# Attention scores in eight tiles of 32 rows by 64 columns, with one score buffer in four half-filled banks

## The chip, the cores and the metric

The kernel runs on one core of a Trainium2 chip. The core has a matmul engine (TensorE, PE in the rows; its weight loads stand apart as PEld), VectorE (DVE), ScalarE (ACT), GpSimd (POOL) and SyncE (SP), which issues most transfers. The metric is the device time of one execution in microseconds. The granted clock in the rows (PEclk) is the share of TensorE's full 2.4 GHz that it was given; at 0.5 it ran at 1.2 GHz.

## What is computed

A decoder layer in float32 on 64 sequences of 64 tokens with 128 features: causal self-attention, cross-attention to a 96-wide context with a small feed-forward, and a block with rotary causal attention and a mixture of eight experts of which each token takes two. All three attentions have 16 heads of 8 features.

```python
x = x + _L0_attn_ref(_layernorm(x), ...)             # causal, 16 heads of 8
x = x + _L0_xattn_ref(_layernorm(x), ctx_768, ...)   # cross, no mask; then relu MLP
x = x + _L0_ffn_ref(_layernorm(x), ...)              # rotary causal, then 8 experts, top 2
...
scores = jnp.einsum('bhqd,bhkd->bhqk', q, k)
scores = jnp.where(causal[None, None], scores, -jnp.inf)
attn = jax.nn.softmax(scores, axis=-1)
out = jnp.einsum('bhqk,bhkd->bhqd', attn, v)
```

## The kernel before

The 4096 tokens lie in 8 tiles of 512 (eight sequences each). Tile and attention (SELF, CROSS, ROTARY; S, C, R below) make 24 jobs, which run in one order on all engines: S0 S1 S2 S3 C0 S4 C1 S5 C2 S6 C3 R0 S7 C4 R1 C5 R2 C6 R3 C7 R4 R5 R6 R7. Behind the jobs come the routing of the tokens, the experts in 72 blocks of 128 rows, and the weighted sum.

A job has four pairs (p = 0 to 3) of two sequences, 128 queries. For a pair, PE makes the scores of all heads (`scores`, L992 to L1013): with a mask, four bf16 products of an identity with the mask rows (L1001) start the banks, and four float32 matmuls (L1011) add the scores. The keys are spread block-diagonally: a row is a feature d of a head, and the tile `kbd` holds for each of eight slots k the 512 keys, zero except in the rows of the heads in slot k. A matmul takes 64 rows (eight heads of eight features, g = 0 or 1) by 64 queries (sequence b = 0 or 1) and streams 8 x 64 = 512 columns; g and b make four tiles of the array. Each float32 matmul shows as two instructions. The results fill two whole banks, and there are two such buffers, `ps_s[0]` and `ps_s[1]`, taken in turn by p.

DVE then takes the maximum of each row and head (`shift_scores`, L1194), subtracts it (L1198, `shifted`) and counts the semaphore `centered`. PE transposes `shifted` (L1023) into a ring of four other banks, ACT writes the exponentials (L1074), PE multiplies them with the values (`attend`, L1039), DVE divides (L1207, L1209). The scores of pair number `pair` wait for `centered >= pair - 1` (L996): the buffer was last read by the pair two before.

What stands where on each engine is written out in `walk` (L167) and in the table `STEPS` (L127), which puts projections, transposes, normalisations of jobs one or two away at eight places in a job (two for each p). On PE the order around the scores is: scores of p + 1; steps of place 0; attend of p - 1; transposes of p; steps of place 1. In p = 3, scores (n+1, 0) stand behind the transposes and before the steps of place 1; then p = 0 of the next job begins with scores (n+1, 1). Between these two PE has only the steps of p = 3, place 1: "xT" (four transposes) when job n + 2 is CROSS, and "hT" (four transposes) when job n - 1 is ROTARY. DVE takes `shift_scores` and the division in the same order, with the normalisation statistics ("st", L1217, L1222) behind the division in p = 0, place 1.

The queries are copied by ACT to `qT`, the keys to `kS`; SP sends the keys of job n + 2 to `kbd` in eight transfers (`spread_keys`, L835 to L848). At the start PE also makes products of weights (`setup_first`, `setup_rotated`, L888 to L909) in the second score buffer. The experts use the four score banks as `g_bank` and `u_bank` (L561, L562).

Of the kernel before, what the change touches and what calls it, by code (L numbers as in the profile page):

```python
# [29 lines left out]
P = 128  # L30
# [19 lines left out]

HALF = HEADS // 2
BANKS = 4

# [11 lines left out]
def slot_row(c):  # L65

    h, d = divmod(c, D)
    return h // HALF * SEQ + d * HALF + h % HALF


def by_slot(w):

    return w.rearrange("p (g k d) -> p g d k", g=2, d=D)


def in_slots(w):

    return w.rearrange("p (g d k) -> p g d k", g=2, d=D)


def constants():

    c = np.zeros((P, C_ALL), np.float32)
    c[:, C_ID:C_ID + P] = np.eye(P)
    half = D // 2
    for o in range(P):
        d = o % D
        if d < half:
            c[slot_row(o + half), C_ROT + slot_row(o)] = -1.0
        else:  # L90
# [5 lines left out]
    c[:, C_COS:C_COS + SEQ] = np.tile(np.repeat(np.cos(emb).T, HALF, axis=0), (2, 1))  # L96
    c[:, C_SIN:C_SIN + SEQ] = np.tile(np.repeat(np.sin(emb).T, HALF, axis=0), (2, 1))
# [144 lines left out]
def _build(nc, ctx, a, out):  # L242
# [317 lines left out]

    g_bank = [ps_s[0][:].rearrange("p h k -> p (h k)")[:, 512 * r:512 * r + HIDDEN] for r in range(2)]  # L561
    u_bank = [ps_s[1][:].rearrange("p h k -> p (h k)")[:, 512 * r:512 * r + HIDDEN] for r in range(2)]  # L562
    h_bank = [ring[2 + r][:, 0:HIDDEN] for r in range(2)]
# [236 lines left out]
    def _(sp):  # L800
# [34 lines left out]
        def spread_keys(n):  # L835
# [48 lines left out]
    def _(pe):  # L884
        mm = nc.tensor.matmul
        setup = ps_s[1][:].rearrange("p h k -> p (h k)").rearrange("p (k c) -> p k c", c=P)

# [104 lines left out]
        def scores(n, p):  # L992

            pair, r, half = n * SUB + p, n % 2, p % 2
            causal = KIND_OF[n] != CROSS
            wait(pe, centered, pair - 1)  # L996
            tiles = [(g, b, slice(SEQ * g, SEQ * g + SEQ), slice(SEQ * b, SEQ * b + SEQ))
                     for g in range(2) for b in range(2)]
            if causal:
                for g, b, half_rows, rows in tiles:  # L1000
                    mm(ps_s[half][rows, HALF * g:HALF * g + HALF, :], identb[half_rows, half_rows],  # L1001
                       maskb[half_rows, :].unsqueeze(1).broadcast_to([SEQ, HALF, SEQ]), start=True, stop=False)
            if p == 0:
                pe.wait_ge(kbd_loaded[r], 16 * HALF * (n // 2 + 1))
# [61 lines left out]
    def _(act):  # L1066
# [44 lines left out]
        def use(name, n):  # L1111
# [11 lines left out]
            if name == "k":  # L1123
                wait(act, kbd_loaded[r], 16 * HALF * (n // 2))
            act.wait_ge(ring_filled, u.filled())
# [34 lines left out]
        act.wait_ge(setup_filled, 1)  # L1160
        given = ps_s[1][:].rearrange("p h k -> p (h k)")[:, 0:4 * P].rearrange("p (k c) -> p k c", c=P)
        for k in range(2):
# [4 lines left out]
        act.wait_ge(weights_loaded, 16 * N_LOADS)  # L1167
        turned = ps_s[1][:].rearrange("p h k -> p (h k)")[:, 0:2 * P].rearrange("p (k c) -> p k c", c=P)
        act.wait_ge(setup_filled, 2)
        nc.scalar.activation(bias_qk[:], ps_s[1][:, 4, 0:2], ACT.Copy)  # L1170
        nc.scalar.activation(w_turned[:], turned, ACT.Copy).then_inc(setup_drained, 1)
# [16 lines left out]
    def _(dve):  # L1188
        V = nc.vector

        def shift_scores(n, p):
            pair = n * SUB + p
            dve.wait_ge(scores_ready, pair + 1)
            V.reduce_max(rmax[p % 2][:], ps_s[p % 2][:], AX.X).then_inc(rmax_ready, 1)  # L1194
            if pair >= 2:
                dve.wait_ge(ring_filled, used("tr", *divmod(pair - 2, SUB), 1).filled())
            dve.wait_ge(rmax_ready, pair + 1)
            V.tensor_tensor(shifted[p % 2][:], ps_s[p % 2][:],  # L1198
                            rmax[p % 2][:].unsqueeze(2).broadcast_to([P, HEADS, SEQ]), ALU.subtract)\
             .then_inc(centered, 1)  # L1200
# [72 lines left out]

        V.memset(kbd[0][:, 0:HALF // 2, :], 0.0).then_inc(keys_cleared[0], 1)
        dve.wait_ge(small_ready, 1)
# [28 lines left out]
    def _(pool):  # L1304
# [50 lines left out]
        def use(name, n):  # L1355
# [12 lines left out]
            elif name in ("qr", "kr"):  # L1368
                u = used(name, n)
                pool.wait_ge(ring_drained[u.bank], u.drained())  # L1370
                if name == "kr":
                    wait(pool, kbd_loaded[r], 16 * HALF * (n // 2))
                    G.tensor_tensor(kS[r][:], rope[:, 2, :], rope[:, 3, :], ALU.add).then_inc(k_rotated, 1)
# [22 lines left out]
        pool.wait_ge(pool_const, 1)  # L1396
        G.memset(kbd[0][:, HALF // 2:, :], 0.0).then_inc(keys_cleared[0], 1)
        steps(first)
# [29 lines left out]
```

## Time and profile before

| | us |
|---|---|
| median of 3 runs | 876.6 (873.65 to 879.79) |
| the profiled execution | 877.41 |
| its span, first to last instruction | 875.6 |
| PE busy in it | 714.8 |
| DVE busy | 506.0 |
| ACT busy | 369.9 |
| POOL busy | 273.5 |

The mean granted clock of the profiled execution is 0.928. The profile gives for each engine the time in which it executed something; a timeline row gives start, length, engine, line, operation, output and inputs, count, and in brackets the idle time before it with what ended it. Ends of matmuls are modelled, so a row of matmuls reaches a little over the start of the next.

### The profile page before, as it was taken

How to read it: one execution, taken by the hardware profiler on the slowest of the kernel's cores; microseconds unless marked ns; L12 is line 12 of the kernel's file. 1: busy time of each engine (PE TensorE's matmuls, PEld its weight loads, DVE VectorE, ACT ScalarE, POOL GpSimd, SP SyncE). 2: the span in 40 equal slices, each digit the busy share in tenths (PEclk: the TensorE clock that was granted, in tenths of full speed). 3: DMA queues.
4: the chain of work that ended last, by engine and by line, in shares of the span. 5: the costliest groups of instructions: out<-in, count | busy, mean ns of one | idle time of the engine just before them, and what ended most of it. 6: DMA issues, size and time to landing. Idle time of an engine off the chain costs nothing.

```text
span 875.6 us, 19982 instructions
## 1 busy us (share of the span) xinstructions
PE 714.8 (82%) x7456; PEld 477.9 (55%) x7457; DVE 506.0 (58%) x1134; ACT 369.9 (42%) x834; POOL 273.5 (31%) x393
## 2 busy tenths in 40 slices
PE   4999999999998999999978899413987888778870
PEld 2566657665666556566655566312655555555550
DVE  4577766666666657666663767393434333344336
ACT  4445554545454453635354334331433333333334
POOL 5001111011113213122122412155555555555530
PEclk9899999999998999999997999655999999999985
DMA  7007000010010100101000011003111111111108
GB/s 189 19 23 232 13 15 22 14 28 9 16 30 4 46 13 22 38 23 37 14 15 23 14 38 39 35 2 117 40 43 37 39 39 39 39 36 36 39 28 288
DMA packets 36799, 39.30 MB, mean 45 GB/s; under 512 B 11824, under 2 KB 26992, under 8 KB 36592
## 3 DMA queue, kind: packets, MB, share of 16 engines
q1 hardware_dynamic: 32112, 28.74, 10.8%
q0 software_dynamic: 4608, 9.45, 3.8%
q8 instruction: 56, 0.92, 0.5%
q14 instruction: 23, 0.19, 0.1%
HBM read 20.86 MB, written 11.01 MB: 36 GB/s over the span
## 4 chain that ended last, share of the span: by engine, by line
PE 52%; DVE 17%; issue 10%; POOL 7%; ACT 6%; another core or an unknown queue 6%; DMA 2%; SPq 1%; DVEq 0%; POOLq 0%; ACTq 0%
PE ps_s L657 7%; PE ring L1039 7%; PE ring L1023 7%; PE ps_s L1011 6%; PE ring L989 5%; DVE rmax L1194 5%; PE ring L673 5%; DVE shifted L1198 4%; PE ring L665 3%; PE ring L913 3%; POOL room L589 2%; PE ring L976 2%; PE ps_s L1001 2%; PE ring L922 2%
## 5 line engine op out<-in xcount | busy, mean ns | idle before, releaser
L1194 DVE TENSOR_REDUCE rmax<-ps_s 128x16 f32<-128x1024 f32 x96 | 116.9, 1217 | 78.7 <-PE ps_s L1011 78.7
L1074 ACT ACTIVATE probsT<-ring 128x512 f32<-128x512 f32 x192 | 104.1, 590 | 132.4 <-PE ring L1023 132.3
L1039 PEld LDWEIGHTS ring<-vbd,probsT 128*64 128x64 f32 x3072 | 99.7, 140 | 53.9 <-issue 35.9
L1198 DVE TENSOR_TENSOR shifted<-ps_s,rmax 128x1024 f32<-128x1024 f32 x96 | 117.6, 1225 | 9.8
L740 DVE SCALAR_TENSOR_TENSOR room<-room,ps_s 128x384 f32<-128x384 f32 x72 | 39.8, 553 | 140.5 <-ACT room L713 105.9
L1039 PE MATMUL ring<-vbd,probsT 128*64 128x18 f32 x3072 | 108.8, 214 | 4.7 <-DVE att L1209 2.1
L657 PE MATMUL ps_s<-w_exp,room 128*128 x288 | 108.4, 500 | 0.5 <-ACT room L707 0.5
L1023 PE MATMUL ring<-const,shifted 128*128 128x128 f32 x768 | 108.4, 286 | 0.0
L1011 PE MATMUL ps_s<-room,qT 64*64 64x512 f32 x768 | 100.8, 606 | 0.0
L610 POOL DMA_INDIRECT y_dram<-room,scatter_rows x72 | 71.1, 987 | 86.6 <-DVE room L749 75.9
L673 PEld LDWEIGHTS ring<-w_exp,room 128*128 128x128 f32 x432 | 56.5, 193 | 63.2 <-issue 57.3
L673 PE MATMUL ring<-w_exp,room 128*128 x432 | 65.0, 287 | 31.6 <-DVE room L749 19.6
L1023 PEld LDWEIGHTS ring<-const,shifted 128*128 128x128 f32 x768 | 85.2, 144 | 3.4 <-issue 0.5
L604 POOL DMA_INDIRECT room<-hn_dram,gather_rows x72 | 70.0, 972 | 29.2 <-issue 21.0
L1318 POOL TENSOR_TENSOR pt<-mv,small 128x4 f32<-128x4 f32 x24 | 4.8, 202 | 232.0 <-DVE mv L1222 232.0
L726 ACT ACTIVATE room<-ring 128x384 f32<-128x384 f32 x72 | 35.3, 490 | 83.7 <-PE ring L665 59.9
L713 ACT ACTIVATE room<-ps_s 128x384 f32<-128x384 f32 x72 | 35.6, 494 | 70.4 <-PE ps_s L657 36.7
L657 PEld LDWEIGHTS ps_s<-w_exp,room 128*128 128x128 f32 x288 | 50.3, 195 | 21.7 <-issue 2.7
L1207 DVE RECIPROCAL rden<-ring 128x16 f32<-128x16 f32 x96 | 24.1, 252 | 39.4 <-PE ring L1039 39.3
L665 PE MATMUL ring<-const,room 128*128 128x128 f32 x216 | 37.5, 283 | 11.5 <-issue 8.5
L743 DVE TENSOR_TENSOR room<-room,ps_s 128x384 f32<-128x384 f32 x72 | 39.9, 554 | 7.4
L989 PE MATMUL ring<-xT,w_f 128*128 128x512 f32 x64 | 39.8, 719 | 3.1 <-DVE att L1209 3.1
(175 smaller groups left out, 959.1 us busy)
## 6 DMA issues: line engine op xcount, KB each, us to landing
room<-kS SPq DMA_DIRECT2D x192, 32.0 KB, 1.9
room<-y_dram SPq DMA_DIRECT2D x16, 256.0 KB, 6.0
room<-in_x SPq DMA_DIRECT2D x8, 256.0 KB, 4.5
hn_dram<-hn SPq DMA_DIRECT2D x8, 256.0 KB, 2.3
base_dram<-base SPq DMA_DIRECT2D x8, 256.0 KB, 2.4
room<-base_dram SPq DMA_DIRECT2D x1, 2048.0 KB
out<-room SPq DMA_DIRECT2D x8, 256.0 KB, 4.6
cin<-in_ctx SPq DMA_DIRECT2D x8, 192.0 KB, 3.1
```

The source lines that it names most:

```text
L604: G.indirect_dma_start(out=xb[r], out_offset=None, in_=hn_rows, in_offset=bass.IndirectOffsetOnAxis(ap=column(gather_rows, i, c), axis=0))\
L610: G.indirect_dma_start(out=y_dram, in_=yb[r], in_offset=None, out_offset=bass.IndirectOffsetOnAxis(ap=column(scatter_rows, i, c), axis=0))\
L657: last = mm(bank[r], xbT[r], weights(e, column, HIDDEN), start=True, stop=True)
L665: last = nc.tensor.transpose(h_bank[r][:, k * P:(k + 1) * P], hh[r][:, k * P:(k + 1) * P], ident)
L673: last = mm(y_bank, hbT[r][:, k * P:(k + 1) * P], weights(e, W_DOWN + k * E, E), start=(k == 0), stop=(k == HC - 1))
L989: last = mm(ps_g[:], w, (cT if kind == CROSS and name == "k" else xT)[:], start=True, stop=True)
L1011: last = mm(ps_s[half][rows, HALF * g:HALF * g + HALF, :], qT[r][half_rows, tok:tok + SEQ], kbd[r][half_rows, :, tok:tok + SEQ], start=not ...
L1023: last = nc.tensor.transpose(ring[u.bank][:, k * P:(k + 1) * P], flat[:, c:c + P], ident)
L1039: last = mm(ring[u.bank][rows, c:c + 2 * (D + 1)], probsT[p % 2][:, k, rows], vbd[r][:, at:at + 2 * (D + 1)], start=True, stop=True)
L1074: nc.scalar.activation(probsT[p % 2][:, 4 * g:4 * g + 4, :], ring[u.bank][:].rearrange("p (k c) -> p k c", c=P), ACT.Exp, scale=SCALE)\
L1194: V.reduce_max(rmax[p % 2][:], ps_s[p % 2][:], AX.X).then_inc(rmax_ready, 1)
L1198: V.tensor_tensor(shifted[p % 2][:], ps_s[p % 2][:], rmax[p % 2][:].unsqueeze(2).broadcast_to([P, HEADS, SEQ]), ALU.subtract)\
```

## The change

The 16 heads are laid out in four groups (`GROUPS`) of four slots (`SLOTS`) with 32 rows (`ROWS`) each, where there were two groups of eight slots with 64 rows. Weights, rotary tables and the key tile follow this layout; `kbd` has four slots of 512 keys, so a job's keys take four transfers of 32 rows where there were eight of 16, and the clearing of `kbd` at the start covers half as much. The scores of a pair are eight matmuls of 32 rows by 64 queries with 4 x 64 = 256 columns. Group g writes the first 256 columns of bank g, so one pair's scores lie in all four banks, and there is one buffer: the scores of a pair wait for `centered >= pair`, the subtraction of the pair just before. The mask takes eight products of 256 columns, still in tiles of 64 rows. DVE's two instructions read the four pieces of 256 columns. `setup_rotated`, whose bank is now part of the one buffer, stands before scores (0, 0).

```diff
 HALF = HEADS // 2
+SLOTS = 4
+GROUPS = HEADS // SLOTS
+ROWS = P // GROUPS
...
-    return h // HALF * SEQ + d * HALF + h % HALF
+    return h // SLOTS * ROWS + d * SLOTS + h % SLOTS
...
-    kbd = [room[r][:, 0:HALF * TILE].rearrange("p (h t) -> p h t", h=HALF) for r in range(2)]
+    kbd = [room[r][:, 0:SLOTS * TILE].rearrange("p (h t) -> p h t", h=SLOTS) for r in range(2)]
...
-    ps_s = [ctx.enter_context(nc.psum_tensor(f"ps_s{r}", [P, HEADS, SEQ], F32)) for r in range(2)]
+    banks = ctx.enter_context(nc.psum_tensor("ps_s", [P, GROUPS, 512], F32))
+    ps_s = banks[:, :, 0:SLOTS * SEQ].rearrange("p g (k s) -> p g k s", k=SLOTS)
...
-            for k in range(HALF):
-                sp.dma_start(kbd[r][k:P:HALF, k, :], kS[r][k:P:HALF, :]).then_inc(kbd_loaded[r], 16)
+            for k in range(SLOTS):
+                sp.dma_start(kbd[r][k:P:SLOTS, k, :], kS[r][k:P:SLOTS, :]).then_inc(kbd_loaded[r], 16)
...
-            wait(pe, centered, pair - 1)
-            tiles = [(g, b, slice(SEQ * g, SEQ * g + SEQ), slice(SEQ * b, SEQ * b + SEQ))
-                     for g in range(2) for b in range(2)]
+            wait(pe, centered, pair)
             if causal:
-                for g, b, half_rows, rows in tiles:
-                    mm(ps_s[half][rows, HALF * g:HALF * g + HALF, :], identb[half_rows, half_rows],
-                       maskb[half_rows, :].unsqueeze(1).broadcast_to([SEQ, HALF, SEQ]), start=True, stop=False)
+                for j in range(GROUPS // 2):
+                    for q in range(2):
+                        for b in range(2):
+                            g, rows, half_rows = 2 * q + j, slice(SEQ * b, SEQ * b + SEQ), slice(SEQ * q, SEQ * q + SEQ)
+                            mm(ps_s[rows, g], identb[half_rows, half_rows],
+                               maskb[half_rows, :].unsqueeze(1).broadcast_to([SEQ, SLOTS, SEQ]), start=True, stop=False)
...
-            for g, b, half_rows, rows in tiles:
+            for b in range(2):
                 tok = (2 * p + b) * SEQ
-                last = mm(ps_s[half][rows, HALF * g:HALF * g + HALF, :], qT[r][half_rows, tok:tok + SEQ],
-                          kbd[r][half_rows, :, tok:tok + SEQ], start=not causal, stop=True)
+                for g in range(GROUPS):
+                    some = slice(ROWS * g, ROWS * g + ROWS)
+                    last = mm(ps_s[SEQ * b:SEQ * b + SEQ, g], qT[r][some, tok:tok + SEQ], kbd[r][some, :, tok:tok + SEQ],
+                              start=not causal, stop=True)
...
+        setup_rotated()
         scores(0, 0)
-        setup_rotated()
...
-            V.reduce_max(rmax[p % 2][:], ps_s[p % 2][:], AX.X).then_inc(rmax_ready, 1)
+            V.reduce_max(rmax[p % 2][:].rearrange("p (g k) -> p g k", g=GROUPS), ps_s, AX.X).then_inc(rmax_ready, 1)
```

Below stands PE's order at the boundary from the first job to the second, before the change: the last transposes of job S0 (`shifted`), mask and scores (1,0) in buffer `ps_s0`, mask and scores (1,1) in buffer `ps_s1`, the query projection (L989), and the attention of the last pair of S0.

```order
L1023 MATMUL ring0<-const,shifted1 128x128 x3
L1001 MATMUL ps_s0<-maskb,identb 64x512 [waits centered]
L1001 MATMUL ps_s0<-maskb,identb 64x512 x3
L1011 MATMUL ps_s0<-room1,qT1 64x512 [waits ring_drained2,kbd_loaded1]
L1011 MATMUL ps_s0<-room1,qT1 64x512 x3
L1001 MATMUL ps_s1<-maskb,identb 64x512 [waits centered]
L1001 MATMUL ps_s1<-maskb,identb 64x512 x3
L1011 MATMUL ps_s1<-room1,qT1 64x512 x4
L989 MATMUL ring1<-xT,w_a 128x512 [waits ring_drained1]
L1039 MATMUL ring2<-vbd0,probsT1 64x18 [waits ring_drained2,ring_drained0,ring_drained3]
```

The same place with the change (the lines have moved: L1023 is L1030, L1001 is L1006, L1011 is L1018, L989 is L993, L1039 is L1046):

```order
L1030 MATMUL ring0<-const,shifted1 128x128 x3
L1006 MATMUL ps_s<-maskb,identb 64x256 [waits centered]
L1006 MATMUL ps_s<-maskb,identb 64x256 x7
L1018 MATMUL ps_s<-room1,qT1 64x256 [waits ring_drained2,kbd_loaded1]
L1018 MATMUL ps_s<-room1,qT1 64x256 x7
L1006 MATMUL ps_s<-maskb,identb 64x256 [waits centered]
L1006 MATMUL ps_s<-maskb,identb 64x256 x7
L1018 MATMUL ps_s<-room1,qT1 64x256 x8
L993 MATMUL ring1<-xT,w_a 128x512 [waits ring_drained1]
L1046 MATMUL ring2<-vbd0,probsT1 64x18 [waits ring_drained2,ring_drained0,ring_drained3]
```

Nothing has changed places here; both groups of scores now go to the one buffer, in twice as many matmuls of half the length, and the second wait on `centered` is for the pair directly before.

PE's order at the start, before the change: mask and scores (0,0), the setup products (L901 to L906), mask and scores (0,1).

```order
L989 MATMUL ring<-xT,w_a 128x512
L1001 MATMUL ps_s<-maskb,identb 64x512 x4
L1011 MATMUL ps_s<-room,qT 64x512 x4
L901 MATMUL ps_s<-const,w_f 128x128 x2
L902 MATMUL ps_s<-cols,ident_slots 128x2
L906 MATMUL ps_s<-const,w_turned 128x128 x2
L1001 MATMUL ps_s<-maskb,identb 64x512 x4
L1011 MATMUL ps_s<-room,qT 64x512 x4
```

And with the change (L901, L902 and L906 are L905, L906 and L910):

```order
L993 MATMUL ring<-xT,w_a 128x512
L905 MATMUL ps_s<-const,w_f 128x128 x2
L906 MATMUL ps_s<-cols,ident_slots 128x2
L910 MATMUL ps_s<-const,w_turned 128x128 x2
L1006 MATMUL ps_s<-maskb,identb 64x256 x8
L1018 MATMUL ps_s<-room,qT 64x256 x8
L1006 MATMUL ps_s<-maskb,identb 64x256 x8
L1018 MATMUL ps_s<-room,qT 64x256 x8
```

The three setup rows have moved ahead of the first mask and scores.

## Rows read from the trace of the kernel before

**Rows 1.** The page, busy us (share of the span) and instructions of each engine.
```profile
PE 714.8 (82%) x7456; PEld 477.9 (55%) x7457; DVE 506.0 (58%) x1134; ACT 369.9 (42%) x834; POOL 273.5 (31%) x393
```

**Rows 2.** Busy time by stretch, attention: length, PE, PEld, DVE, ACT, POOL, PEclk, DMA.
```profile
23.50:548.50 525.00, 489.96 (x6301) 324.07 (x6300) 349.21 (x676) 251.45 (x495) 100.70 (x187) 0.97 0.11 32
```

**Rows 3.** Groups by line: busy us, mean ns of one, idle before, releaser.
```profile
L1198 DVE TENSOR_TENSOR shifted<-ps_s,rmax 128x1024 f32<-128x1024 f32 x96 | 117.6, 1225 | 9.8
L1194 DVE TENSOR_REDUCE rmax<-ps_s 128x16 f32<-128x1024 f32 x96 | 116.9, 1217 | 78.7 <-PE ps_s L1011 78.7
...
L1011 PE MATMUL ps_s<-room,qT 64*64 64x512 f32 x768 | 100.8, 606 | 0.0
```

**Rows 4.** Timeline, boundary S0 to S1: start, us, engine, line, operation, count.
```profile
43.70 1.03 PE L1011 MATMUL ps_s<-room,qT 64*64 64x512 f32 x8
...
44.56 0.39 PE L1001 MATMUL ps_s<-maskb,identb 64*64 64x512 bf16 x4
...
44.80 1.23 DVE L1194 TENSOR_REDUCE rmax<-ps_s 128x16 f32<-128x1024 f32 x1 [1.68 <-PE ps_s L1011]
...
46.13 1.23 DVE L1198 TENSOR_TENSOR shifted<-ps_s,rmax 128x1024 f32<-128x1024 f32 x1
```

**Rows 5.** Timeline, boundary C2 to S6, with "xT" between the scores.
```profile
196.41 0.66 PE L913 MATMUL ring<-const,xh 128*128 128x128 f32 x4
...
197.00 0.41 PE L1001 MATMUL ps_s<-maskb,identb 64*64 64x512 bf16 x4
...
197.89 1.23 DVE L1198 TENSOR_TENSOR shifted<-ps_s,rmax 128x1024 f32<-128x1024 f32 x1
```

**Rows 6.** Timeline, where values on PE (L922) wait for DVE's division.
```profile
344.42 0.29 DVE L1209 TENSOR_TENSOR att<-ring,rden 128x128 f32<-128x128 f32 x1
...
344.86 1.15 PE L922 MATMUL ring<-w_f,xT 128*64 128x64 f32 x32 [1.20 <-DVE att L1209]
```

**Rows 7.** Timeline of PE, one masked pair; the second row is the window to 203.0.
```profile
202.40 0.41 PE L1001 MATMUL ps_s<-maskb,identb 64*64 64x512 bf16 x4
202.64 0.60 PE L1011 MATMUL ps_s<-room,qT 64*64 64x512 f32 x4
...
202.64 1.03 PE L1011 MATMUL ps_s<-room,qT 64*64 64x512 f32 x8
203.60 0.33 PE L913 MATMUL ring<-const,att 128*128 128x128 f32 x1
```

**Rows 8.** Timeline of PE at the start: first mask, setup, second mask.
```profile
23.58 0.64 PE L1001 MATMUL ps_s<-maskb,identb 64*64 64x512 bf16 x4
...
25.86 0.69 PE L901 MATMUL ps_s<-const,w_f 128*128 128x128 f32 x2
...
28.45 0.41 PE L1001 MATMUL ps_s<-maskb,identb 64*64 64x512 bf16 x4 [0.47 <-ACT w_f L1173]
```

**Rows 9.** PE's waits: us in total, times, longest.
```profile
PE ring L913 <- ACT probsT L1074: 12.2, 6, 2.8
...
PE ring L972 <- ACT probsT L1074: 2.5, 1, 2.5
PE ring L913 <- ACT fres L1089: 2.4, 1, 2.4
```

**Rows 10.** Busy time by stretch, the 7 us after a pause (PEclk third from the end).
```profile
211.35:218.35 7.00, 7.00 (x94) 5.57 (x95) 2.62 (x5) 3.05 (x6) 0.00 (x0) 1.00 0.01 2
275.81:282.81 7.00, 7.00 (x48) 5.28 (x48) 1.87 (x4) 3.87 (x9) 1.74 (x2) 0.53 0.00 0
...
369.97:376.97 7.00, 7.00 (x63) 6.00 (x64) 1.35 (x4) 3.16 (x6) 0.00 (x0) 0.76 0.01 4
...
444.09:451.09 7.00, 7.00 (x80) 4.63 (x80) 1.93 (x4) 4.45 (x10) 0.27 (x2) 0.76 0.01 2
472.33:479.33 7.00, 7.00 (x49) 5.09 (x50) 0.64 (x3) 4.43 (x8) 0.00 (x0) 0.59 0.00 0
501.95:508.95 7.00, 7.00 (x96) 5.09 (x100) 2.50 (x7) 5.19 (x12) 1.51 (x2) 1.00 0.01 4
```

More of the change, by code:

```diff
@@ L67, in slot_row @@
     h, d = divmod(c, D)
-    return h // HALF * SEQ + d * HALF + h % HALF
+    return h // SLOTS * ROWS + d * SLOTS + h % SLOTS
 def by_slot(w):
-    return w.rearrange("p (g k d) -> p g d k", g=2, d=D)
+    return w.rearrange("p (g k d) -> p g d k", g=GROUPS, d=D)
 def in_slots(w):
-    return w.rearrange("p (g d k) -> p g d k", g=2, d=D)
+    return w.rearrange("p (g d k) -> p g d k", g=GROUPS, d=D)
 def constants():
@@ L95, in constants @@
     emb = np.concatenate([freqs, freqs], axis=-1)
-    c[:, C_COS:C_COS + SEQ] = np.tile(np.repeat(np.cos(emb).T, HALF, axis=0), (2, 1))
-    c[:, C_SIN:C_SIN + SEQ] = np.tile(np.repeat(np.sin(emb).T, HALF, axis=0), (2, 1))
+    c[:, C_COS:C_COS + SEQ] = np.tile(np.repeat(np.cos(emb).T, SLOTS, axis=0), (GROUPS, 1))
+    c[:, C_SIN:C_SIN + SEQ] = np.tile(np.repeat(np.sin(emb).T, SLOTS, axis=0), (GROUPS, 1))
     q, k = np.arange(P)[:, None] % SEQ, np.arange(SEQ)[None, :]
@@ L559, in there @@
         return not isinstance(i, int) or 0 <= i * UNROLL + c < BLOCKS
-    g_bank = [ps_s[0][:].rearrange("p h k -> p (h k)")[:, 512 * r:512 * r + HIDDEN] for r in range(2)]
-    u_bank = [ps_s[1][:].rearrange("p h k -> p (h k)")[:, 512 * r:512 * r + HIDDEN] for r in range(2)]
+    g_bank = [banks[:, r, 0:HIDDEN] for r in range(2)]
+    u_bank = [banks[:, 2 + r, 0:HIDDEN] for r in range(2)]
     h_bank = [ring[2 + r][:, 0:HIDDEN] for r in range(2)]
@@ L885, in _ @@
         mm = nc.tensor.matmul
-        setup = ps_s[1][:].rearrange("p h k -> p (h k)").rearrange("p (k c) -> p k c", c=P)
+        setup = banks[:, 2, :].rearrange("p (k c) -> p k c", c=P)
         def setup_first():
@@ L992, in scores @@
         def scores(n, p):
-            pair, r, half = n * SUB + p, n % 2, p % 2
+            pair, r = n * SUB + p, n % 2
             causal = KIND_OF[n] != CROSS
-            wait(pe, centered, pair - 1)
-            tiles = [(g, b, slice(SEQ * g, SEQ * g + SEQ), slice(SEQ * b, SEQ * b + SEQ))
-                     for g in range(2) for b in range(2)]
+            wait(pe, centered, pair)
             if causal:
-                for g, b, half_rows, rows in tiles:
-                    mm(ps_s[half][rows, HALF * g:HALF * g + HALF, :], identb[half_rows, half_rows],
-                       maskb[half_rows, :].unsqueeze(1).broadcast_to([SEQ, HALF, SEQ]), start=True, stop=False)
+                for j in range(GROUPS // 2):
[4 more added lines that the diff above has]
+                               maskb[half_rows, :].unsqueeze(1).broadcast_to([SEQ, SLOTS, SEQ]), start=True, stop=False)
             if p == 0:
-                pe.wait_ge(kbd_loaded[r], 16 * HALF * (n // 2 + 1))
+                pe.wait_ge(kbd_loaded[r], 16 * SLOTS * (n // 2 + 1))
                 if KIND_OF[n] == ROTARY:
@@ L1123, in use @@
             if name == "k":
-                wait(act, kbd_loaded[r], 16 * HALF * (n // 2))
+                wait(act, kbd_loaded[r], 16 * SLOTS * (n // 2))
             act.wait_ge(ring_filled, u.filled())
@@ L1160, in _ @@
         act.wait_ge(setup_filled, 1)
-        given = ps_s[1][:].rearrange("p h k -> p (h k)")[:, 0:4 * P].rearrange("p (k c) -> p k c", c=P)
+        given = banks[:, 2, :].rearrange("p (k c) -> p k c", c=P)
         for k in range(2):
@@ L1167, in _ @@
         act.wait_ge(weights_loaded, 16 * N_LOADS)
-        turned = ps_s[1][:].rearrange("p h k -> p (h k)")[:, 0:2 * P].rearrange("p (k c) -> p k c", c=P)
+        turned = banks[:, 2, 0:2 * P].rearrange("p (k c) -> p k c", c=P)
         act.wait_ge(setup_filled, 2)
-        nc.scalar.activation(bias_qk[:], ps_s[1][:, 4, 0:2], ACT.Copy)
+        nc.scalar.activation(bias_qk[:], banks[:, 2, 2 * P:2 * P + 2], ACT.Copy)
         nc.scalar.activation(w_turned[:], turned, ACT.Copy).then_inc(setup_drained, 1)
@@ L1197, in shift_scores @@
             dve.wait_ge(rmax_ready, pair + 1)
-            V.tensor_tensor(shifted[p % 2][:], ps_s[p % 2][:],
-                            rmax[p % 2][:].unsqueeze(2).broadcast_to([P, HEADS, SEQ]), ALU.subtract)\
+            V.tensor_tensor(shifted[p % 2][:].rearrange("p (g k) s -> p g k s", g=GROUPS), ps_s,
+                            rmax[p % 2][:].rearrange("p (g k) -> p g k", g=GROUPS).unsqueeze(3)
+                            .broadcast_to([P, GROUPS, SLOTS, SEQ]), ALU.subtract)\
              .then_inc(centered, 1)
@@ L1371, in use @@
                 if name == "kr":
-                    wait(pool, kbd_loaded[r], 16 * HALF * (n // 2))
+                    wait(pool, kbd_loaded[r], 16 * SLOTS * (n // 2))
                     G.tensor_tensor(kS[r][:], rope[:, 2, :], rope[:, 3, :], ALU.add).then_inc(k_rotated, 1)
@@ L1396, in _ @@
         pool.wait_ge(pool_const, 1)
-        G.memset(kbd[0][:, HALF // 2:, :], 0.0).then_inc(keys_cleared[0], 1)
+        G.memset(kbd[0][:, SLOTS // 2:, :], 0.0).then_inc(keys_cleared[0], 1)
         steps(first)
```

2 lines of the change are left out of this document (1 added, 1 removed).

## The prediction

> **What bounds the kernel now.** I read the page's busy line first, then busy time by stage, then the groups by line, then the timeline around the scores. TensorE (PE) has the largest share of the span [rows 1]. The stage that the change touches, the 24 attention jobs from the first scores to the last, takes 525 us, and PE is busy for 490 of them at a granted clock of 0.97; VectorE (DVE) for 349 [rows 2]. So PE's program order sets this stage, with 35 us of PE waits in it, and a microsecond taken from or put into PE's stream there is a microsecond of the run. The experts and the combination behind it use the same four banks in the same way before and after; I give them no change.
>
> Per pair of sequences DVE makes one maximum (1.22 us) and one subtraction (1.23 us) on the scores, 96 times each. The 96 groups of score matmuls had 0.0 us of idle time in front of them [rows 3]: they never wait for DVE or for keys. The timeline at a job boundary shows why they need not [rows 4]. PE makes scores (1,0) from 43.70 and goes on at 44.56 with the mask of scores (1,1), while DVE reads (1,0) from 44.80 and ends its subtraction at 46.13 + 1.23 = 47.36. PE is 47.36 - 44.56 = 2.80 us ahead of DVE, and only the second buffer allows that.
>
> **The wait that the change adds.** With one buffer the mask of (1,1) may start only when the subtraction of (1,0) has ended. What counts is PE's other work between two groups of scores. Between p = 0 and p = 1 the order has nothing, or one or two groups of four transposes: "xT" when the job after next is a CROSS job (8 of 23 boundaries), "hT" when the job before was ROTARY (6). From the list of jobs, 11 boundaries have neither, 10 have one, 2 have both. With one, PE is ahead by less: 197.89 + 1.23 - 197.00 = 2.12 us [rows 5]; with both I take 1.6 (a second group of transposes costs about what the first did, 0.6 or a bit less). At every other place attention, transposes and a projection lie between (about 3.5 us or more, against DVE's 2.6), so I expect no wait there beyond tenths.
>
> Both sides shift alike when the scores get shorter, so these leads become waits, plus the way from the end of DVE's instruction to PE's start. That I take from a place where PE waits for DVE: 344.42 + 0.29 = 344.71 to 344.86, 0.15 us [rows 6]. Sum: 11 x 2.80 + 10 x 2.12 + 2 x 1.6 + 23 x 0.15 = 30.8 + 21.2 + 3.2 + 3.5 = **58.7 us**. Queued behind the waiting mask on PE are the scores (1,1), the query projection, the attention of the last pair and the transposes of this one; DVE's next maximum, and through it the statistics that start the next normalisation, wait for them. DVE has no work that it could do earlier meanwhile: its next item is the maximum of (1,1).
>
> **What the change saves.** In a pair with a mask PE takes from 202.40 to 203.60, 1.20 us: mask 0.24, then two rounds of four overlapping matmuls (four stand within 0.60, all eight within 1.03, so a round is 0.43), then 0.10 until the next instruction of another tile shape [rows 7]. The new tiles have 256 columns, so a round is 0.21. If all eight of them overlap as the four do now, the scores cost 0.43 instead of 0.86. The mask stays at two rounds of half the length, 0.24, but it keeps 64-row tiles while the scores now have 32 rows: the 0.10 of a change of shape is paid once more. So a masked pair saves 0.43 - 0.10 = 0.33, an unmasked one 0.43: 64 x 0.33 + 32 x 0.43 = **35 us**. No row of this trace has a 32-row tile. The nearest rows show four tiles at once and no more; if only four of the new ones overlap, nothing is saved and the change of shape costs 64 x 0.10 = 6 us. I take the full overlap, since the four of today already differ in rows and in columns, and keep both ends, 35 saved and 6 lost. The Trainium skill, TensorEngine Tiling (Array Packing), section Available Configurations, lists 32x64 as eight independent tiles; by it the term is the 35 us, and no run shown here bears it out yet.
>
> DVE's two instructions read the same 1024 elements in four pieces; I leave their time, and 5% more on them would add about 23 x 0.13 = 3 us. The four transfers per job instead of eight, and the halved clearing of the key tiles, save nothing: the scores never waited for keys [rows 3].
>
> **The start.** The setup products share a bank with the scores, so they now come before scores (0,0). Today PE starts these at 23.58, the setup at 25.86, and the mask of (0,1) at 28.45 [rows 8]. The setup block is thus 2.6 us. Now: 23.58 + 2.6 of setup, 0.9 of mask and scores, 0.25 until DVE starts, 2.56 on DVE (44.80 to 47.36), 0.15 back: about 30.0, that is **1.5 us** late.
>
> **The clock.** PE now pauses 23 times for 1.6 to 2.9 us. In this stage it had eight pauses of 1.4 us and over, with 12.2 + 2.5 + 2.4 = 17.1 us in them [rows 9]. In the 7 us after each, the granted clock was 1.00 three times, 0.76 three times, 0.59 and 0.53 [rows 10] (six of the eight stand there; the other two read 1.00 and 0.76). So five of eight pauses were followed by time at 1.2 GHz, at a price of 7 x 0.24 = 1.7 us up to 7 x 0.47 = 3.3 us; over all eight, (3 x 1.7 + 2.9 + 3.3) / 8 = 1.4 us each. The new pauses are followed by dense work (scores and a 512-column projection), so I take the small price at the same rate: 23 x 5/8 x 1.7 = **24 us**, between 0 and 23 x 1.4 = 32.
>
> **Sum.** The profiled execution took 877.4 us (span 875.6 and 1.8 around it), 0.8 above the median of 876.6. 877.4 + 58.7 + 1.5 + 24 - 35 = 926.6, against the median 926: slower by about 5%.
>
> **The rivals.**
> The clock holds. Three of the eight pauses had no loss behind them, two of about 1.9 us and one of 2.6. Then 902. Against it: pauses of this length were mostly followed by a loss, and there are 23 of them.
> The small tiles don't overlap eightfold. With only four at once the 35 us become 6 lost: 877.4 + 58.7 + 1.5 + 24 + 6 = 968, at half the gain 947. For it speaks only that no row shows such a tile.
> The other side: the new waits replace old ones. PE has 35 us of waits in this stage, 17.1 of them in the eight long pauses, which wait for a normalisation on POOL and ScalarE (ACT). Were that chain not itself held up, PE's delay would be paid back there. If all 35 us went and the clock held, the time would be 902 - 35 = 867; it decides from 25 us paid back on (877). Against it: the chain begins with DVE's statistics behind the maximum of (n,1), which now starts later by the same wait.
> The buffer was never needed. TensorE: Matmul & The Clock Gate in the Trainium skill, section HAM oscillation, reports a kernel in which PSUM double-buffering gave no further gain. As a mechanism here: PE would find other work while DVE reads; with no wait and no pauses the time would be 877.4 + 1.5 - 35 = 844. The leads of 2.80 and 2.12 us [rows 4, 5] speak against it: PE takes its instructions in order, and the next one is the mask that needs the buffer.
>
> **How the numbers follow.** Forecast as summed, with its own range of 908 to 945 (clock loss 6 to 32, saved score time 24 to 35): 0.55. Clock holds: 0.18. Overlap missing or half: 0.18. Waits paid back: 0.06. Buffer not needed: 0.03. The range must leave out no more than 0.2: it drops the last two (0.09) and the upper part of the missing overlap (about 0.09), and runs from 896 to 960. About 1% is what a measurement of this kernel can tell from no change, so the marks are 868 and 885. Faster: the buffer rival and part of the paid-back one, 0.05. Same: the rest of that and a mix of a held clock with half of it paid back, 0.05. Slower: 0.90.
>
> **What would show it.** In the changed profile the mask or score matmul of (n+1,1) should wait for the subtraction at each of 23 boundaries, 2.9 us at the plain ones and 2.2 at those with one group of transposes, some 55 to 60 us in the view of waits; a sum under 35 would say that DVE or PE's order was read wrongly. All sixteen instructions of a group of scores should lie within about 0.6 us; 1.0 would mean that four tiles overlap, not eight. Maximum and subtraction should stay near 1.22 us. The granted clock of the attention stage should fall from 0.97 to about 0.93; at 0.97 the clock term was wrong. The first maximum should start near 27.3. The stage from the first to the last score should grow by about 50 us, and the stretch behind it by nothing; growth behind it would mean that a cause is missing here.

## The result and the profile after

Beside the kernel before on one chip, ten timed executions each, the changed kernel took 951.69 us (median; 947.53 to 960.19) against 873.28 (870.42 to 883.19): a ratio of 1.089, 95% interval 1.0837 to 1.0942. It is slower, by more than the forecast and inside its range. The profiled execution took 943.85 us, the shortest of the changed kernel's, so the two traces lie 66.4 us apart and the medians 78.4. The accounts below are of the traces. Ratios leave out executions that were disturbed, while medians and ranges keep them; it matters in one run below, the second one of the eight tiles in spread order, where three of six were left out.

The page of the changed kernel, span and busy us (share) by engine:

```profile
span 942.0 us, 21934 instructions
...
PE 732.9 (78%) x8480; PEld 506.9 (54%) x8481; DVE 506.1 (54%) x1134; ACT 371.1 (39%) x834; POOL 270.4 (29%) x393
```

PE is busy for 18 us more than in [rows 1], DVE as long as before. Next, busy time by stretch, from the mask of the second pair to the last scores, and from there to the end. Columns: stretch, length, PE, PEld, DVE, ACT, POOL, granted clock, DMA share, GB/s. First the kernel before:

```profile
28.45:540.73 512.28, 479.60 (x6162) 316.84 (x6162) 341.96 (x660) 246.09 (x482) 97.81 (x182) 0.97 0.10 31
...
540.73:875.60 334.87, 220.69 (x1232) 153.90 (x1224) 151.57 (x447) 113.36 (x329) 163.63 (x186) 0.87 0.18 57
```

The changed kernel, between the same two events and behind them:

```profile
30.60:612.20 581.60, 496.03 (x7173) 341.54 (x7174) 345.66 (x659) 246.83 (x482) 97.81 (x182) 0.89 0.08 27
...
612.20:942.00 329.80, 223.01 (x1240) 158.12 (x1224) 152.00 (x447) 113.80 (x329) 163.12 (x186) 0.85 0.19 58
```

The second mask is 30.60 - 28.45 = 2.15 us late, the stage grows by 581.60 - 512.28 = 69.3 us, and the stretch behind it is 5.1 us shorter: together 66.4. PE's waits for the subtraction, of which [rows 3] had none (columns: us, times, longest):

```profile
PE ps_s L1006 <- DVE shifted L1205: 37.1, 18, 2.7
PE ps_s L1018 <- DVE shifted L1205: 21.9, 10, 2.7
```

PE's timeline at the boundary from S0 to S1, the place of [rows 4], and at a pair with a mask in full clock:

```profile
46.27 1.09 PE L1030 MATMUL ring<-const,shifted 128*128 128x128 f32 x8
47.29 0.41 PE L1006 MATMUL ps_s<-maskb,identb 64*64 64x256 bf16 x8
47.63 0.69 PE L1018 MATMUL ps_s<-room,qT 32*64 32x256 f32 x16
51.03 0.41 PE L1006 MATMUL ps_s<-maskb,identb 64*64 64x256 bf16 x8 [2.71 <-DVE shifted L1205]
51.38 0.69 PE L1018 MATMUL ps_s<-room,qT 32*64 32x256 f32 x16
51.99 1.13 PE L993 MATMUL ring<-xT,w_a 128*128 128x512 f32 x2
53.05 1.11 PE L1046 MATMUL ring<-vbd,probsT 128*64 128x18 f32 x32
54.09 1.09 PE L1030 MATMUL ring<-const,shifted 128*128 128x128 f32 x8
...
56.20 0.41 PE L1006 MATMUL ps_s<-maskb,identb 64*64 64x256 bf16 x8
56.54 0.69 PE L1018 MATMUL ps_s<-room,qT 32*64 32x256 f32 x16
57.16 0.65 PE L917 MATMUL ring<-const,att 128*128 128x128 f32 x4
```

The wait of 2.71 us stands where [rows 4] had the next mask 0.86 us behind the start of the scores. The scores of 16 instructions lie in 0.69 us: eight tiles do overlap. At the boundary from S5 to C2 the same projection, attention and transposes behind the same wait look like this:

```profile
205.95 0.83 PE L1018 MATMUL ps_s<-room,qT 32*64 32x256 f32 x16 [2.72 <-DVE shifted L1205]
206.71 2.08 PE L993 MATMUL ring<-xT,w_a 128*128 128x512 f32 x2
...
208.72 1.90 PE L1046 MATMUL ring<-vbd,probsT 128*64 128x18 f32 x32
...
210.55 1.97 PE L1030 MATMUL ring<-const,shifted 128*128 128x128 f32 x8
```

The projection takes 2.08 us instead of 1.13, attention and transposes 1.90 and 1.97 instead of 1.11 and 1.09: this is the 1.2 GHz level, right behind a pause of 2.72 us.

DVE's two instructions, from the page's groups by line, cost what they did in [rows 3]:

```profile
L1201 DVE TENSOR_REDUCE rmax<-ps_s 128x16 f32<-128x1024 f32 x96 | 117.2, 1221 | 109.9 <-PE ps_s L1018 109.8
...
L1205 DVE TENSOR_TENSOR shifted<-ps_s,rmax 128x1024 f32<-128x1024 f32 x96 | 117.6, 1225 | 9.9
```

**The account.** Of the 59.0 us of waits one of 2.65 stands ahead of the second mask and is part of the start; 56.4 remain in the stage. The scores save about 26 us (worked out further down). 69.3 - 56.4 + 26 = 39 us are left for the clock, net of what other waits gave back. The rows of the stage give that part too. PE's idle time there, length less busy time, was 512.28 - 479.60 = 32.7 us before and is 581.60 - 496.03 = 85.6, or 29.2 without the 56.4: the old waits shrank by 3.5 us. And PE is busy for 496.03 us with work that would take 479.60 - 26 at the old clock, about 43 more. The granted clock agrees: time lost to the lower level is (1 - granted clock) x length, 0.11 x 581.6 = 64 us after and 0.03 x 512.3 = 15 before, 49 more, with 3 us of rounding on each; part of it falls into the waits, where it costs nothing.

### The profile page after: what moved, and what is told of

Read it like the earlier page. It is cut to its first block, busy times and chain, and to the rows that moved or that the text cites. A ratio compares the mean times of both kernels' runs of the same rounds, so it can differ in the third digit from the quotient of the medians.

```text
span 942.0 us, 21934 instructions
## 1 busy us (share of the span) xinstructions
PE 732.9 (78%) x8480; PEld 506.9 (54%) x8481; DVE 506.1 (54%) x1134; ACT 371.1 (39%) x834; POOL 270.4 (29%) x393
## 4 chain that ended last, share of the span: by engine, by line
PE 57%; DVE 16%; issue 8%; POOL 6%; ACT 6%; another core or an unknown queue 4%; DMA 2%; SPq 1%; DVEq 0%; POOLq 0%; ACTq 0%
PE ring L1030 8%; PE ring L1046 8%; PE ps_s L661 8%; PE ring L993 7%; PE ps_s L1018 6%; DVE shifted L1205 5%; DVE rmax L1201 5%; PE ring L677 5%; PE ring L669 3%; PE ring L917 3%; PE ring L926 2%; PE ps_s L1006 2%; POOL room L593 2%; PE ring L980 2%
## 5 line engine op out<-in xcount | busy, mean ns | idle before, releaser
L1046 PEld LDWEIGHTS ring<-vbd,probsT 128*64 128x64 f32 x3072 | 105.9, 147 | 59.5 <-issue 44.6
L1046 PE MATMUL ring<-vbd,probsT 128*64 128x18 f32 x3072 | 115.1, 219 | 5.0 <-DVE att L1217 2.6
L1030 PE MATMUL ring<-const,shifted 128*128 128x128 f32 x768 | 115.6, 298 | 0.3 <-DVE att L1217 0.3
L661 PE MATMUL ps_s<-w_exp,room 128*128 x288 | 112.1, 514 | 0.5 <-ACT room L711 0.5
L1030 PEld LDWEIGHTS ring<-const,shifted 128*128 128x128 f32 x768 | 91.2, 151 | 4.4 <-issue 1.5
L1018 PE MATMUL ps_s<-room,qT 32*64 32x256 f32 x1536 | 73.9, 444 | 21.9 <-DVE shifted L1205 21.9
L1006 PE MATMUL ps_s<-maskb,identb 64*64 64x256 bf16 x512 | 28.2, 298 | 37.6 <-DVE shifted L1205 37.1
L1275 DVE TENSOR_TENSOR room<-ring,const 128x512 f32<-128x512 f32 x32 | 22.1, 691 | 53.3 <-PE ring L993 53.2
L1018 PEld LDWEIGHTS ps_s<-room,qT 32*64 32x64 f32 x1536 | 23.9, 140 | 48.5 <-DVE shifted L1205 27.0
L993 PE MATMUL ring<-xT,w_f 128*128 128x512 f32 x64 | 47.3, 840 | 2.7 <-DVE att L1217 2.7
```

What stands on the lines that cost most here:

```text
L661: last = mm(bank[r], xbT[r], weights(e, column, HIDDEN), start=True, stop=True)
L993: last = mm(ps_g[:], w, (cT if kind == CROSS and name == "k" else xT)[:], start=True, stop=True)
L1006: mm(ps_s[rows, g], identb[half_rows, half_rows], maskb[half_rows, :].unsqueeze(1).broadcast_to([SEQ, SLOTS, SEQ]), start=True, stop=False)
L1018: last = mm(ps_s[SEQ * b:SEQ * b + SEQ, g], qT[r][some, tok:tok + SEQ], kbd[r][some, :, tok:tok + SEQ], start=not causal, stop=True)
L1030: last = nc.tensor.transpose(ring[u.bank][:, k * P:(k + 1) * P], flat[:, c:c + P], ident)
L1046: last = mm(ring[u.bank][rows, c:c + 2 * (D + 1)], probsT[p % 2][:, k, rows], vbd[r][:, at:at + 2 * (D + 1)], start=True, stop=True)
```

## The experiments

Each ran beside the kernel before on its chip, and ratios are to that. For all of them the stage is read between the same two events, from the second pair's mask to the last scores.

### The wait without the tiles

The kernel before, with its two buffers and 64-row tiles, made to wait as with one buffer.

```diff
-            wait(pe, centered, pair - 1)
+            wait(pe, centered, pair)
```

> The kernel before with one edit: the scores wait for the subtraction of the pair directly before (centered >= pair), though the two buffers stay. Tiles, order and transfers are those of before. Theory (waits, and the clock that falls because of them): 873 + 11 x 2.80 + 10 x 2.12 + 2 x 1.6 + 23 x 0.06 = 930 by the waits alone, and about 40 more by the clock, so 960 to 980, with a granted clock of the attention stage near 0.88 instead of 0.96. Rival (what the change costs beyond its waits comes from the 32-row tiles): 925 to 935 and a clock that stays at 0.95 or more.

Measured: 944.33 us (941.41 to 948.88) against 866.95 (861.22 to 874.86), ratio 1.0853 (1.0785 to 1.0922). PE's waits for the subtraction (us, times, longest):

```profile
PE ps_s L1001 <- DVE shifted L1198: 34.0, 17, 2.7
PE ps_s L1011 <- DVE shifted L1198: 21.9, 11, 2.7
```

The stage of the same kernel, busy time by stretch:

```profile
29.13:624.73 595.60, 515.33 (x6162) 335.57 (x6162) 345.64 (x659) 246.64 (x482) 97.79 (x182) 0.91 0.09 27
```

The time lies between the two expectations. Waits of 55.9 us make the stage 83.3 us longer: 27 us beyond the waits, while the granted clock falls from 0.97 to 0.91. The clock itself costs more than these 27: PE is busy for 515.33 us with the work that took 479.60, 36 more, and its other idle time fell from 32.7 to 595.60 - 515.33 - 55.9 = 24.4, so 8 us of old waits were paid back. So the wait with its clock makes the whole slowdown; the tiles, put on top of it (1.0853 to 1.089), give nothing that the intervals can tell, although 26 us of matmul time fell away.

### Useless work in the pauses

The changed kernel, with products that nobody reads in front of the wait at the boundaries. The wait ends when it did; only PE is not idle.

```diff
+            if p == 1 and n > 0:
+                ...
+                for k in range((5, 4, 2)[between]):
+                    mm(ring[u.bank][:, 0:256], ident, w_given[:, 0:2, :].rearrange("p k c -> p (k c)"),
+                       start=True, stop=True)
             wait(pe, centered, pair)
```

> The changed kernel; at each of the 23 boundaries PE makes five, four or two extra products of 128x128 by 256 columns (about 0.43 us each, nobody reads them) between the two groups of scores, into the ring bank that PE overwrites next, so that it works where it would wait. The wait itself is as long as before. Theory (the pauses lower the clock): the clock of the attention stage returns to 0.95 or more, and the time falls by 30 to 45 us to 907 to 922, although PE does more work. Rival (the clock doesn't depend on the pauses, or costs nothing): 950 to 956.

Measured: 902.79 us (900.27 to 905.81), ratio 1.0377 (1.0318 to 1.0437), 4 us under the first theory's range. (That range went out from 873 us for the kernel before, which took 866.95 on this chip; by the ratio it is 906, 1 us under.) PE's timeline at the boundary of S0 and S1:

```profile
47.65 0.69 PE L1026 MATMUL ps_s<-room,qT 32*64 32x256 f32 x16
48.27 2.43 PE L1006 MATMUL ring<-w_given,const 128*128 128x256 f32 x10
51.05 0.41 PE L1014 MATMUL ps_s<-maskb,identb 64*64 64x256 bf16 x8 [0.36 <-DVE shifted L1213]
```

Its stage, busy time by stretch:

```profile
30.52:581.46 550.94, 506.54 (x7372) 362.04 (x7372) 344.63 (x659) 246.68 (x482) 97.85 (x182) 0.96 0.09 29
```

The mask comes at 51.05, as in the changed kernel (51.03): nothing was released earlier, and PE does more. Yet the stage is 30.7 us shorter than the changed kernel's 581.60, and the ratio falls from 1.089 to 1.038. This much of the slowdown is the clock behind idle time, not the idle time.

### The waits spread away

Both kernels, with the scores and the subtraction of (n+1, 0) moved from the end of p = 3 to its head, so that every pair of score groups has attention and transposes between. The same edit in both:

```diff
-            if p < SUB - 1:
-                scores(n, p + 1)
+            pair = (n, p + 1) if p < SUB - 1 else (n + 1, 0)
+            if pair[0] < N_JOBS:
+                scores(*pair)
...
-            if p == SUB - 1 and n + 1 < N_JOBS:
-                scores(n + 1, 0)
-                shift(n + 1, 0)
```

The changed kernel so:

> The changed kernel with one rule of the walk altered on all engines: the scores of the next job's first pair and its maximum and subtraction stand at the head of p = 3, where the other pairs have theirs, and no longer at its end. So attention and eight transposes (2.1 us and more) lie between any two groups of scores. Theory: nearly all of the 59 us of waits and the clock loss go, the shorter scores stay (about 26 us): 873 - 26 + up to 15 of short waits = 847 to 862, faster than the kernel before. Rival (the 32-row tiles cost by themselves, or the work at the boundary is late for another reason): 875 or more.

The kernel before so:

> The kernel before with the same altered rule of the walk, so with two buffers and 64-row tiles. It shows what the order alone is worth. Theory: PE has no waits at the boundaries to lose, so 865 to 876, within 1% of before. Rival (the order itself gains, by giving ScalarE more time for the exponentials): under 864.

Measured: the eight tiles 864.39 us (857.07 to 868.95), ratio 0.9973 (0.9938 to 1.0009), short of the expectation by 2 us as timed and by 9 by the ratio; the kernel before 856.01 us (852.13 to 858.96), ratio 0.9834 (0.9772 to 0.9895), 9 us better than expected and in the range of the rival, that the order itself gains. PE's waits for the subtraction with the eight tiles:

```profile
PE ps_s L1004 <- DVE shifted L1203: 11.3, 17, 2.6
PE ps_s L1016 <- DVE shifted L1203: 10.4, 12, 1.2
```

Their stage, busy time by stretch:

```profile
30.33:541.01 510.68, 464.24 (x7173) 326.62 (x7174) 341.44 (x659) 245.32 (x482) 97.52 (x182) 0.95 0.10 31
```

The stage of the kernel before in the same order, which has no such wait:

```profile
28.37:530.52 502.15, 474.02 (x6161) 310.41 (x6162) 341.60 (x660) 244.09 (x482) 97.51 (x182) 0.98 0.11 32
```

The order of the scores, not the buffer, was what could be bettered: with two buffers and the old tiles it is the fastest kernel here. For the eight tiles it takes away 37 of the 59 us of waits, and with them nearly the whole slowdown. But their shorter scores, 28 us less in this order, don't make them faster than the old tiles: 21.7 us of waits stay (with 2.65 of them ahead of the stage), and the clock is 0.95 instead of 0.98. The expectation of the old tiles took the order to be worth nothing to a kernel without waits; its stage became 512.28 - 502.15 = 10.1 us shorter. PE is busy for 5.6 us less with the same work, which is the clock (0.97 to 0.98), and idle for 4.6 less, of which 1.5 are the waits for the exponentials that the rival named, 12.2 us in [rows 9] and 10.7 now.

### The tiles alone, with equal waits

The spread kernel with the old tiles, made to wait as with one buffer (the edit of the first experiment).

> The kernel before, with its 64-row tiles, the scores of every pair spread evenly over the quarters of a job (as in the run of the old scores in spread order, ratio 0.983), and only one thing more: the scores wait for the subtraction of the pair just ahead, as a single buffer would make them. Against the run of the eight tiles in spread order (ratio 0.997) it has the same waits and differs in the tiles alone. Theory (the waits that are left, each 0.2 to 1.25 us and some 20 us together, cost their length and about as much again in clock, and the eight tiles give 26 us in TensorE's work): some 20 us of waits are in it, the stretch at the lower clock is about as long as with the eight tiles (57 us against 19 without waits), and it lies 35 to 45 us above the spread kernel without waits: ratio 1.02 to 1.035. Rival (the eight tiles, with a quarter of the rows in each, are what lowers the clock, and the short waits cost only their length): the lower clock stays near 20 to 30 us and the ratio is 1.002 to 1.012.

Measured: 877.66 us (872.02 to 880.75) against 863.85 (858.46 to 870.97), ratio 1.0135 (1.0081 to 1.0189). PE's waits for the subtraction:

```profile
PE ps_s L1009 <- DVE shifted L1196: 10.3, 12, 1.2
PE ps_s L999 <- DVE shifted L1196: 8.3, 16, 1.2
```

Its stage, busy time by stretch:

```profile
29.05:555.41 526.36, 482.98 (x6162) 313.72 (x6162) 341.54 (x659) 244.51 (x482) 97.84 (x182) 0.97 0.10 30
```

The ratio lies between the two theories and nearer to the rival. Against the spread kernel without waits the stage is 24.2 us longer for 18.6 us of waits: short waits cost 6 us beyond their length (9 in PE's busy time, of which other waits gave 3 back), not as much again. 2 x 0.03 x 526 = 32 us of the stage ran at 1.2 GHz, near the rival's 20 to 30. Against the eight tiles in the same order the waits in the stage are alike (18.6 and 21.7 - 2.65 = 19.1 us), and the stages differ by 526.36 - 510.68 = 15.7 us in favour of the eight tiles. That is what is left of 28: PE is busy for 482.98 - 464.24 = 18.7 us less with the eight tiles, since the clock is 0.95 instead of 0.97 (0.05 x 511 = 26 us lost against 0.03 x 526 = 16), and idle for 3.0 us more. (A second trace of the spread eight tiles read 0.96 instead of 0.95 with the same stage, 510.83 us: the length repeats to 0.2 us, the clock to 0.01, which is 5 us.) The idle time is in the waits for the exponentials, first with the old tiles, then with the eight:

```profile
PE ring L911 <- ACT probsT L1072: 10.8, 6, 2.8
...
PE ring L915 <- ACT probsT L1079: 13.3, 6, 3.2
```

Four of these waits grew by about half a us, and the lower clock stands behind them. Here is one of the four, with the 7 us behind it, again first with the old tiles and then with the eight:

```profile
328.36 0.63 PE L911 MATMUL ring<-const,xh 128*128 128x128 f32 x4 [1.25 <-ACT probsT L1072]
328.36:335.36 7.00, 7.00 (x72) 4.82 (x72) 1.91 (x5) 3.05 (x6) 0.00 (x0) 1.00 0.00 0
...
317.72 0.63 PE L915 MATMUL ring<-const,xh 128*128 128x128 f32 x4 [1.74 <-ACT probsT L1079]
317.72:324.72 7.00, 7.00 (x63) 4.54 (x63) 1.24 (x3) 3.15 (x6) 0.00 (x0) 0.56 0.00 0
```

With the old tiles the four waits are 1.24 to 1.47 us, and the clock behind each is 1.00. With the eight tiles they are 1.73 to 1.93, and it is 0.76, 0.56, 0.51 and 1.00; in the second trace 0.76, 0.55, 0.51 and 0.76. That is 7 x 1.17 = 8 of the 10 us. So most of what the eight tiles lose in the clock here lies behind waits for ScalarE that became longer, presumably because PE comes to them sooner. It is read from the places; no run took these waits away, and their length alone doesn't decide, since the kernel before has 1.00 behind two waits of 1.92 us, at 211.35 [rows 10] and at 324.47.

The traces of the pair in the old order look alike, 595.60 (0.91) against 581.60 (0.89), 14 us. But there the traced execution with the old tiles is the longest of its four and that with the eight tiles the shortest, and the medians, 77.4 and 78.4 us above the kernel before, show no gain. In the medians the spread pair is 1.0135 - 0.9973 = 1.6%, 14 us, apart.

### Do the short waits lower the clock too?

The eight tiles in spread order, with one or two useless products ahead of fifteen of the waits that are left; then with those in only eleven places, beside the kernel without any.

```diff
+            few = {n: 1 for n in (1, 2, 4, 11, 12, 13, 20, 22)} | {n: 2 for n in (6, 8, 10, 15, 17, 19, 21)}
+            if p == 1 and n in few:
+                ...
+                for k in range(few[n]):
+                    mm(ring[u.bank][:, 0:256], ident, w_given[:, 0:2, :].rearrange("p k c -> p (k c)"),
+                       start=True, stop=True)
```

The second has `(1, 2, 4, 11)` in the first list.

> The eight tiles in spread order (ratio 0.997, waits of 21.7 us left, 57 us at the lower clock), with one or two products of 128 x 128 on 256 columns, which nobody reads, put ahead of the wait at the second pair of fifteen of the jobs, where TensorE waits 0.65 to 1.25 us; about 9 us of the waiting is filled, and no wait ends sooner. Theory (the waits that are left lower the clock): the stretch at the lower clock shrinks from 57 us to about 35 to 45, the time falls by 6 to 11 us, ratio 0.985 to 0.990. Rival (the clock is lowered by the eight tiles themselves or by something else): ratio 0.995 to 1.003, the lower clock as before.

> The eight tiles in spread order with products that nobody reads in eleven of the fifteen places: the four places are left out where, in the run before this one, the products themselves waited for their bank (5.2 us for the attention's division, in four waits), so that they held the scores up. Theory (the short waits that are left lower the clock): those 5 us come back, the stretch at the lower clock stays near the 36 us of that run instead of 56, and the kernel is 5 to 10 us faster than the eight tiles in spread order without such products, run beside it. Rival (what the waits cost is their length alone): the two are equal within 0.4%.

> The eight tiles in spread order once more, on the same chip and beside the kernel with products in the waits that are left. As before: ratio 0.993 to 1.001 by both theories; what is read is its distance to that kernel (5 to 10 us slower by the theory, equal within 0.4% by the rival).

Measured: fifteen places 865.93 us (859.41 to 876.18), ratio 1.0008 (0.9974 to 1.0042); eleven places 875.42 us (866.8 to 878.96) against 875.72 (869.17 to 880.98), ratio 0.9997 (0.9962 to 1.0031); none, on that chip, 872.98 us (864.11 to 879.87), ratio 0.9896 (0.9847 to 0.9946), under its expectation, which the ratio of the medians, 0.997, meets. With fifteen places the clock rose as the theory had it, from 0.95 to 0.97, but the time didn't follow, nor did the stage by more than 1.9 us:

```profile
30.96:539.70 508.74, 465.06 (x7217) 325.82 (x7218) 341.34 (x659) 245.21 (x482) 97.53 (x182) 0.97 0.10 31
```

The products themselves were held up, since their bank was still being read (the view of PE's waits):

```profile
PE ring L1004 <- DVE att L1223: 5.2, 4, 1.3
```

With eleven that is gone; their stage, busy time by stretch:

```profile
30.51:537.89 507.38, 466.15 (x7210) 326.97 (x7210) 341.35 (x659) 245.38 (x482) 97.85 (x182) 0.96 0.10 31
```

The kernel without products, traced on the same chip, has 510.83 us there: 3.4 us more, and nothing of it shows in the time: the medians with and without are 0.3% apart, as the rival had it. The theory that these waits cost as much clock as the long ones fell. The previous experiment says how little there was to win: 6 us beyond the length in 18.6 of waits, of which the eleven places fill less than half.

**Not tried.** The free half of each of the four banks could hold a second buffer, but then PE would write into a bank of which DVE reads the other half at that moment. The Trainium skill, PSUM — Partial Sum Buffer, section PSUM bank collisions raise a hardware error, calls that a collision; no run here shows it, since no kernel let two engines into one bank at a time. A second buffer in banks of its own would need all eight, and the ring has four of them. So the eight tiles with two buffers have no measurement.

## Why the prediction was right, and where it was off

**The wait: right.** It stands at each of the 23 boundaries, in the three classes of the sum: 2.72 us eleven times, 2.13 ten times, 1.69 twice. That is 54.6 us where 58.7 were worked out. The leads of [rows 4, 5] were read well; the way from DVE's end to PE's start, taken as 0.15 from [rows 6], is 0.05 in the rows below, and the view counts a wait only from the modelled end of the matmuls ahead, 0.07 late each time (48.32 instead of 47.63 + 0.62 at the first boundary). That the view's total, 59.0, falls on the 58.7 is chance: it holds one wait of 2.65 us at the start, which belongs to the start term, and four of 0.39 to 0.65, which the prediction left at tenths.

**The saved score time: eight tiles overlap, but 35 us were 26.** A masked pair that stands alone goes from 1.20 [rows 7] to 57.16 - 56.20 = 0.96 us. The mask with the change of shape takes 56.54 - 56.20 = 0.34, as worked out; the scores take 57.16 - 56.54 = 0.62 instead of 0.53, with the second eight matmuls starting 0.27 us behind the first where the prediction had 0.21. An unmasked one goes from 1.02 to 0.62. At the eleven boundaries without transposes the old kernel's two pairs shared a change of shape and save less; two unmasked ones there go from 1.87 (137.94 to 139.81 in the trace before) to 2 x 0.62. The sum is about 26 us in this order, and 64 x 0.24 + 32 x 0.40 = 28 in the spread order, where every pair stands alone. The Trainium skill, TensorEngine Tiling (Array Packing), section Available Configurations, has 32x64 as eight independent tiles; the 16 instructions in 0.69 us agree with it. The rival of four at once (1.0 us) fell.

**The start: 1.5 us forecast, 2.15 measured.** The setup ended as forecast, by chance: it began at 23.09 instead of 23.58 and took 3.1 us instead of 2.6, so that the first mask starts at 26.23. But the first maximum began at 28.06, not 27.3, since mask and scores took 26.80 + 1.16 - 26.23 = 1.73 us where 0.9 had been put for them. They ran at 1.2 GHz: the clock from 26.23 to 27.96 was 0.50, and the same rows take 0.41 and 0.69 us in the full clock above.

```profile
26.23 0.64 PE L1006 MATMUL ps_s<-maskb,identb 64*64 64x256 bf16 x8 [0.47 <-ACT w_f L1180]
...
26.80 1.16 PE L1018 MATMUL ps_s<-room,qT 32*64 32x256 f32 x16
28.06 1.23 DVE L1201 TENSOR_REDUCE rmax<-ps_s 128x16 f32<-128x1024 f32 x1 [11.53 <-PE ps_s L1018]
29.32 1.23 DVE L1205 TENSOR_TENSOR shifted<-ps_s,rmax 128x1024 f32<-128x1024 f32 x1
...
30.60 0.64 PE L1006 MATMUL ps_s<-maskb,identb 64*64 64x256 bf16 x8 [2.65 <-DVE shifted L1205]
```

**The clock: the term that was mis-sized.** The prediction put 24 us, with 32 as the top; 39 came net, about 43 in PE's busy time, and the stage's clock fell to 0.89 where 0.93 was foreseen. It took the smallest of the losses seen in [rows 10], 1.7 us, for five of eight pauses, because dense work follows. 39/23 = 1.7 us is the loss for every one of the 23 pauses, not for five in eight of them. It also asked only what the pauses do. The first experiment, with the same pauses and the old tiles, loses 27 us net; that this is near the 24 is partly luck, since its clock cost 36 and other waits gave 8 back. By the traces the eight tiles add the other 12, and no term of the sum had that. Filling the pauses, which changes nothing else, took 30.7 us from the stage and 0.05 from the ratio, so the cause of the larger part is shown.

The forecast held by the width of its range. The clock was 15 us more, the saved time 9 less and the start 0.6 later than forecast, all in one direction; the 5 us behind the stage and 2 of waits went the other way.

**The rivals.** The clock did not hold. Little was paid back: the waits stand in full, PE's other idle time in the stage shrank by 3.5 us of 32.7, and the stretch behind the stage is shorter by 5 us. The buffer was needed, as PE takes its instructions in order.

**What stays open.** The medians are 12 us further apart than the traces. The changed kernel's timed executions ran at mean granted clocks between 0.852 and 0.881, the profiled one at 0.874, and those at 0.852 to 0.856 took 957 to 960 us; that they differ by the clock is likely, but no trace of them is on record. Reckoned from the medians with the waits and starts of the traces, the clock would cost 78.4 - 56.4 - 2.2 + 26 = 46 us net with the eight tiles and 77.4 - 55.9 - 0.7 = 21 with the old ones, so the share of the eight tiles lies somewhere between 12 and 25. Why they lower the clock is argued for the spread order, from the longer waits for ScalarE, and open for the old one. The 5 us behind the stage need no cause of their own: the two traces of the eight tiles in spread order, on two chips, have 326.0 and 334.0 us there.

## What to carry to other kernels

Before a second buffer is given up, read how far the writer runs ahead of the reader at the narrowest place of the order: that lead becomes the wait, to within a tenth of a us. Add the clock to it: pauses of 2 to 3 us cost between a third and half their length again here. And try the order first: moving one group of scores by one step removed most of the wait, and made the kernel with two buffers faster by 1.7% without any new tiles.

## What the runs showed of the hardware

- Work that nobody reads shortens a run: PE was busy for 10.5 us more in the stage, which took 30.7 us less.
- Pauses of mostly 1.7 to 2.7 us cost 27 us beyond their 55.9 by the traces, 21 by the medians; pauses of 0.2 to 1.3 us cost 6 beyond 18.6.
- Halving the length of the matmuls by using all eight tiles freed 26 to 28 us of PE's time. At equal waits 15.7 of them came out of the stage in the spread order; in the old order two traces show 14 and the medians none. The granted clock was 0.02 lower with them in both (0.91 to 0.89, 0.97 to 0.95), in the spread order behind waits for ScalarE that had grown from 1.24 to 1.47 us to 1.73 to 1.93.
- PE started 0.05 us after the end of the DVE instruction that it waited for (29.32 + 1.23 = 30.55 to 30.60).
